# Softplus of the filter layer made two batches ahead, with modulus and positive part both taken on ScalarE

### What is the reference?

```python
def softplus_b(x):
    bx = BETA * x            # BETA = 0.5
    return jnp.where(bx > THRESHOLD, x, 1.0 / BETA * jnp.log1p(jnp.exp(jnp.minimum(bx, THRESHOLD))))
h = softplus_b(rbf @ W1 + b1) @ W2 + b2        # rbf: 50000 x 48
ef = (edge_f @ W3 + b3) @ W4 + b4              # edge_f: 50000 x 64
m = new_node[src] * h + ef
out = segment_sum(m, dst)
x = layernorm(x + out)
```

### What was edited?

The radial products, ScalarE's part and VectorE's part of the softplus of a batch move one step earlier. ScalarE takes modulus and positive part from `pZ`; VectorE adds the two parts in SBUF and no longer reads `pZ`. `low` has two buffers, `soft` three. radial(b) waits for ScalarE's positive part of batch b-1 instead of VectorE's sum.

```diff
-        low = sb(ctx, "low", [D, UK])
-        soft = sb(ctx, "soft", [D + 1, 2, UK])
+        low = sb(ctx, "low", [D, 2, UK])
+        soft = sb(ctx, "soft", [D + 1, 3, UK])
...
                 def radial(b):
                     pe.wait_ge(s_in[b % SB], 16 * U * (b // SB + 1))
                     if b:
-                        pe.wait_ge(s_soft, b)
+                        pe.wait_ge(s_relu, b)
...
-                for st in range(-1, WB + 1):
+                for st in range(-2, WB + 1):
                     if 0 <= st < WB:
                         filters(st)
                         keep_busy(pe, pF, busy, 3)
-                    if st + 1 < WB:
-                        radial(st + 1)
+                    if st + 2 < WB:
+                        radial(st + 2)
                     if 0 <= st - 1:
                         sums(st - 1)
                         keep_busy(pe, pF, busy, 3)
-                    if st + 1 < WB:
+                    if 0 <= st + 1 < WB:
                         features(st + 1)
                         keep_busy(pe, pF, busy, 3)
...
                 def softplus(b):
                     act.wait_ge(s_Z, b + 1)
-                    if b:
-                        act.wait_ge(s_soft, b)
-                    act.activation(low[:, :].rearrange("d (i e) -> d i e", i=2), pZ[:, :, 0:HK], ACT.Abs).then_inc(s_abs, 1)
+                    if b >= 2:
+                        act.wait_ge(s_soft, b - 1)
+                    lo = low[:, b % 2, :]
+                    act.activation(lo.rearrange("d (i e) -> d i e", i=2), pZ[:, :, 0:HK], ACT.Abs).then_inc(s_abs, 1)
+                    if b >= 3:
+                        act.wait_ge(s_H, b - 2)
+                    act.activation(soft[0:D, b % 3, :].rearrange("d (i e) -> d i e", i=2), pZ[:, :, 0:HK], ACT.Relu).then_inc(s_relu, 1)
                     act.wait_ge(s_abs, b + 1)
-                    act.activation(low[:, :], low[:, :], ACT.Exp, scale=-1.0).then_inc(s_exp, 1)
+                    act.activation(lo, lo, ACT.Exp, scale=-1.0).then_inc(s_exp, 1)
                     act.wait_ge(s_exp, b + 1)
-                    act.activation(low[:, :], low[:, :], ACT.Ln, bias=1.0).then_inc(s_ln, 1)
+                    act.activation(lo, lo, ACT.Ln, bias=1.0).then_inc(s_ln, 1)
...
                 def softplus(b):
                     dve.wait_ge(s_ln, b + 1)
-                    if b >= 2:
-                        dve.wait_ge(s_H, b - 1)
-                    dve.scalar_tensor_tensor(soft[0:D, b % 2, :].rearrange("d (i e) -> d i e", i=2), pZ[:, :, 0:HK], 0.0,
-                                             low[:, :].rearrange("d (i e) -> d i e", i=2), ALU.max, ALU.add).then_inc(s_soft, 1)
+                    dve.wait_ge(s_relu, b + 1)
+                    dve.tensor_tensor(soft[0:D, b % 3, :], soft[0:D, b % 3, :], low[:, b % 2, :], ALU.add).then_inc(s_soft, 1)
```

More of the change, by code:

```diff
@@ L1387, in window_filter @@
         names = ("s_w", "s_w34", "s_fold", "s_we", "s_one", "s_two", "s_v", "s_Z", "s_E", "s_H", "s_G", "s_soft", "s_used", "s_msg", "s_hot",
-                 "s_Gused", "s_rstd", "s_y", "s_mv", "s_out", "s_low", "s_exp", "s_ln", "s_var", "s_std", "s_ready")
+                 "s_Gused", "s_rstd", "s_y", "s_mv", "s_out", "s_low", "s_exp", "s_ln", "s_relu", "s_var", "s_std", "s_ready")
         (s_w, s_w34, s_fold, s_we, s_one, s_two, s_v, s_Z, s_E, s_H, s_G, s_soft, s_used, s_msg, s_hot,
-         s_Gused, s_rstd, s_y, s_mv, s_out, s_abs, s_exp, s_ln, s_var, s_lnv, s_scale) = (sem(ctx, n) for n in names)
+         s_Gused, s_rstd, s_y, s_mv, s_out, s_abs, s_exp, s_ln, s_relu, s_var, s_lnv, s_scale) = (sem(ctx, n) for n in names)
         s_in, s_left = ([sem(ctx, n) for _ in range(SB)] for n in ("s_in", "s_left"))
@@ L1470, in filters @@
                     for u in range(U):
-                        ins = pe.matmul(pH[b % 2][:, u * D:(u + 1) * D], soft[:, b % 2, u * K:(u + 1) * K], w2[:, :], start=True, stop=True)
+                        ins = pe.matmul(pH[b % 2][:, u * D:(u + 1) * D], soft[:, b % 3, u * K:(u + 1) * K], w2[:, :], start=True, stop=True)
                     ins.then_inc(s_H, 1)
@@ L1527, in normalise @@
                         act.dma_start(pair(g), y[:, :, :, :].rearrange("i h u d -> i (h u) d")).then_inc(s_out, 16)
-                for st in range(-1, WB + 5):
-                    if st + 1 < WB:
-                        softplus(st + 1)
+                for st in range(-2, WB + 5):
+                    if st + 2 < WB:
+                        softplus(st + 2)
                     if st % 2 and 0 <= (st - 3) // 2 < WB // 2:
```

### What did one profiled run look like?

The page is one execution under the profiler, slowest core; times in us unless marked ns, Lnnn a source line. Parts: engine busy times, 40 slices in busy tenths (PEclk is TensorE's granted clock), DMA queues, the critical chain, the costliest instruction groups (busy, mean ns, idle before and its releaser), DMA issues. The chain is left out here.

```text
span 5486.9 us, 73233 instructions
## 1 busy us (share of the span) xinstructions
PE 4573.5 (83%) x20178; PEld 3653.0 (67%) x20253; DVE 3648.1 (66%) x10281; ACT 1463.8 (27%) x3457; POOL 3138.4 (57%) x2805
## 2 busy tenths in 40 slices
PE   7929999889998899999577777598888888888882
PEld 4518999788887566666476676376666666666662
DVE  8854444477777455555477777347777777777786
ACT  0001111111111344444233333222322223222221
POOL 0017777666665555555377776336655565656643
PEclk9965555555555677788555555555555555555555
DMA  4033444333333333344234433211111111111110
GB/s 99 0 111 79 86 87 88 77 79 79 80 79 70 79 82 83 81 87 87 65 88 94 96 96 78 54 30 36 40 32 34 40 35 39 35 33 38 36 24 12
DMA packets 776393, 348.91 MB, mean 64 GB/s; under 512 B 664079, under 2 KB 723179, under 8 KB 773639
## 3 DMA queue, kind: packets, MB, share of 16 engines
q1 hardware_dynamic: 441027, 197.74, 14.8%
q0 software_dynamic: 82112, 84.18, 7.9%
q10 hardware_dynamic: 253000, 64.01, 5.3%
HBM read 255.81 MB, written 89.86 MB: 63 GB/s over the span
## 5 line engine op out<-in xcount | busy, mean ns | idle before, releaser
L1111 POOL DMA_INDIRECT rows<-scaled,w_src x1000 | 955.1, 955 | 408.7 <-issue 302.0
L1435 POOL DMA_INDIRECT rows<-x,w_src x500 | 475.3, 951 | 401.5 <-DVEq L1562 255.8
L1695 POOL DMA_INDIRECT rows<-x,w_src x500 | 563.3, 1127 | 208.0 <-issue 151.4
L2112 PE MATMUL pY<-wyv,rowsT 67*128 67x387 f32 x1000 | 663.8, 815 | 0.0
L2051 POOL DMA_INDIRECT rows<-x,w_src x500 | 557.7, 1115 | 142.6 <-issue 141.4
L2058 POOL TENSOR_TENSOR cen<-cen,gamma 100x1280 f32<-100x1280 f32 x75 | 253.5, 3380 | 646.1 <-DVE cen L2365 646.0
L2135 PE MATMUL pO<-vw,hot 128*100 128x192 f32 x1000 | 427.6, 529 | 70.0 <-DVE vw L2327 63.5
L1257 PE MATMUL pA<-hot,rows 128*64 128x100 f32 x2000 | 380.8, 376 | 76.4 <-DVE hot L1306 62.4
L2299 DVE TENSOR_TENSOR prod<-pY,xd 128x390 f32<-128x390 f32 x250 | 140.4, 562 | 442.1 <-ACT value L2197 442.1
L2112 PEld LDWEIGHTS pY<-wyv,rowsT 67*128 67x128 f32 x1000 | 315.4, 321 | 151.8 <-issue 138.3
L2136 PE MATMUL pO<-ws,xT 65*100 65x192 f32 x1000 | 406.8, 508 | 0.0
(11 more groups left out here) (288 smaller groups left out, 9049.6 us busy)
## 6 DMA issues: line engine op xcount, KB each, us to landing
hotT<-rel_rows SPq DMA_DIRECT2D x100, 500.0 KB
stackT<-in_edge_T_dram SPq DMA_DIRECT2D x500, 56.0 KB
rows<-x,w_src POOLq DMA_INDIRECT x1500, 3.2
rows<-scaled,w_src POOLq DMA_INDIRECT x1000
xin<-in_x_dram ACTq DMA_DIRECT2D x100, 125.0 KB
hidden<-y SPq DMA_DIRECT2D x100, 125.0 KB
scaled<-y SPq DMA_DIRECT2D x100, 125.0 KB
xin<-hidden ACTq DMA_DIRECT2D x100, 125.0 KB
```

Of the source, the lines that this page charges most:

```text
L1111: pool.indirect_dma_start(self.rows[:, h, u, 0:D], None, self.table, bass.IndirectOffsetOnAxis(ap=self.k.w_src[:, t:t + 1].bitcast(U32), a ...
L1435: pool.indirect_dma_start(rows[:, b % RB, u, :], None, x, bass.IndirectOffsetOnAxis(ap=k.w_src[:, t:t + 1].bitcast(U32), axis=0)).then_inc ...
L1695: pool.indirect_dma_start(rows[:, b % RB, u, :], None, x, bass.IndirectOffsetOnAxis(ap=k.w_src[:, t:t + 1].bitcast(U32), axis=0)).then_inc ...
L2112: ins = pe.matmul(pY[p % 2][:, i, 0:Y3 + HD], rowsT[:, t // Q % 2, t % Q, :], wyv[:, :], start=True, stop=True)
```

### How long did it take before?

| | us |
|---|---|
| time, median of 3 | 5497.77 (5484.13 to 5499.58) |
| profiled execution, its own time | 5492.27 |
| its span | 5486.9 |
| first to last `soft` operation of the filter layer | 1799.8 to 2667.5 |
| TensorE busy in the span | 4573.5 (83%) |
| VectorE busy | 3648.1 (66%) |
| ScalarE busy | 1463.8 (27%) |
| GpSimd busy | 3138.4 (57%) |

### What happened to the run time?

New time over old: 0.9618, so faster.

| | before | after |
|---|---|---|
| median, us | 5494.66 (4 runs, 5484.13 to 5499.58) | 5273.56 (4 runs, 5266.25 to 5300.5) |
| ratio | | 0.9618 (95%: 0.9587 to 0.965) |
| span of the profiled execution, us | 5486.9 | 5267.2 |
| first to last `soft` of VectorE, us | 867.7 | 635.9 |

Ratios are formed from undisturbed runs alone and need not equal the quotient of the medians.

What follows compares the result with a forecast made beforehand. The prediction took TensorE, paced by its clock, to bound the filter layer. Removing 66 waits of 0.53 us saved 35 us, 5497.8 to 5463; a slightly steadier clock made 5460 us likeliest, 8 times in 10 between 5370 and 5510.

Steps and rivals of the forecast that it cites:

- low-level steps unchanged: Filter layer at 1.2 GHz: about 33 steps of 12.07 us, with no wait for `soft`, were to stay as they were.
- The sum: Filter layer: 66 x 0.53 = 35 us less, so 5497.8 - 35 = 5463 us for the kernel.
- 0.53 us per high step: Filter layer at 2.4 GHz: TensorE's wait for `soft` goes in each of about 66 steps of 7.10 us, 35 us less.
- The risk: Filter layer: without its wait TensorE falls to 1.2 GHz more often; 17 moved steps give 5557 us; slower: 0.14.
- a moved step: Filter layer: a step moved from 2.4 to 1.2 GHz costs 12.07 - 6.57 = 5.5 us; seven would cancel the gain.

### Why was the forecast too small?

**What was right.** TensorE bounded the layer; at 2.4 GHz it stood idle 0.44 to 0.53 us per step for a VectorE pass (the one that finishes `soft`, the softplus) that came last in VectorE's step, and preparing the softplus two batches ahead removed that wait. The added ScalarE pass (measured 0.686 us, estimated 0.8) and VectorE's unchanged 0.82 us show no cost: with both of them and the old order the kernel took 1.0004 of the time before (0.9957 to 1.005).

**The step that failed: "low-level steps unchanged".** The sum took the 33 steps of 12.07 us at the 1.2 GHz level as given and counted only the wait in the other 66. In fact the idle time was what the clock fell for. Main cause of the outcome: without it TensorE holds 2.4 GHz from about 40 us after the start of the layer to its end, and nearly all the steps of 12.07 us become steps of 6.3 us. Shown by three runs: with the two-batch order alone the kernel took 5277.4 us, 0.9664 of the time before on that chip (0.9572 to 0.9755); with the division of work and the buffers alone the ratio was 1.0004; and with the order unchanged, the wait still there, but its idle time filled with two more products on constants whose result nobody reads, it took 5322.3 us, a ratio of 0.9762 (0.9679 to 0.9845), at a granted clock of 1.00. By the last, the larger part of the gain, 2.4 of 3.4% though the intervals overlap, comes from the clock and not from the wait itself.

**A term that was too small: 0.53 us per high step.** The step went from 7.10 and 7.03 us, in turn, to 6.3, some 0.75 us. The filter products load `soft` itself as their weights, so while TensorE waited for it this load could not run under the products before (it stood 0.93 to 1.03 us, the products 0.44 to 0.53):

```profile
2557.09 1.19 PEld L1471 LDWEIGHTS pH<-w,soft 65*128 65x128 f32 x10 [1.03 <-DVE soft L1569]
```

The products then took 1.33 us for 1.23, and they no longer began 0.17 us ahead of the modelled end of those before, as in the kernel after (there they start at 2206.68 us, and the bf16 products run to 2206.85). With the mended terms, and the mean high step of 7.06 us, which makes it about 65 high steps and 34 low ones: 65 x 0.75 + 34 x (12.07 - 6.31) = 49 + 196 = 245 us, less some 15 for the two and a half low steps at the start, is 230; measured were 231.8 between the first and the last addition.

**The risk was seen with the wrong sign.** The forecast named the clock as its strongest danger, falling more often once the wait was gone, and priced a moved step at 5.5 us. The price was near; the sign and the number, some 30 steps the other way, were not. The profile before held a hint, though no proof: all five falls of the clock came out of stretches in which TensorE idled for `soft` in each step. Which of the two it was, the wait or the clock's own course, only the run with the gap filled could tell.

**What stays open.** No run takes away the wait and keeps the idle time in a regular place. With two of the products on constants left out of each step in the new order, the idle time came in bursts when TensorE overtook GpSimd's gathers, and the clock fell with five of six of them (0.65 in the 5 us with 2.23 us idle, 0.50 after). The time to the first rise of the clock in the layer differed between executions, from 3 us in the run with the gap filled to 85 us with the order alone, and no run shows why; nor was it tried what sets the length of a low stretch.

### What carries over to other kernels?

Where the granted clock alternates in a stage that TensorE bounds, price an idle time of TensorE by the low-level steps it brings, not by its own length: here 0.5 us per step cost about 140 us of a layer of 868 us, besides the waits themselves (867.7 - 700.4 with the gap filled, less some 27 for an earlier first rise of the clock, which may be chance). A test that needs no new order is to fill the gap with products on constants; if the clock holds, move the producer of the waited-for data a step earlier, which also takes the wait away. Then look at the engine next in line: GpSimd's gathers, five of 1.26 us, leave hardly anything below the new step of 6.3 us.

### What did the runs show that was not expected?

In the kernel before the high clock lasted the same time each time. Windows of 1 us, those in which the clock changed:

```profile
1868.00:1869.00 1.00, 1.00 (x9) 0.88 (x9) 0.82 (x1) 0.50 (x2) 0.00 (x0) 0.88 0.18 33
1956.00:1957.00 1.00, 1.00 (x5) 0.45 (x4) 0.88 (x2) 0.00 (x0) 0.71 (x1) 0.99 0.78 173
2021.00:2022.00 1.00, 1.00 (x7) 1.00 (x7) 0.93 (x8) 1.00 (x4) 0.07 (x1) 0.58 0.21 33
2110.00:2111.00 1.00, 1.00 (x4) 0.24 (x2) 0.97 (x4) 0.00 (x0) 0.88 (x1) 0.79 0.79 187
2175.00:2176.00 1.00, 1.00 (x9) 1.00 (x10) 0.97 (x6) 0.80 (x3) 0.00 (x0) 0.78 0.14 33
2264.00:2265.00 1.00, 1.00 (x5) 0.42 (x3) 0.90 (x5) 0.32 (x1) 0.69 (x2) 0.59 0.78 186
2329.00:2330.00 1.00, 1.00 (x9) 0.76 (x9) 0.62 (x1) 0.28 (x1) 0.00 (x0) 0.98 0.15 25
2417.00:2418.00 1.00, 1.00 (x4) 0.27 (x2) 0.97 (x3) 0.00 (x0) 0.94 (x1) 0.89 0.79 173
2506.00:2507.00 1.00, 1.00 (x9) 1.00 (x9) 0.97 (x6) 0.89 (x3) 0.00 (x0) 0.74 0.19 33
2595.00:2596.00 1.00, 1.00 (x4) 0.27 (x3) 0.93 (x4) 0.09 (x1) 0.69 (x2) 0.64 0.83 195
```

A mean of 0.88 between the levels 0.50 and 1.00 is a rise after 0.24 of the 1 us, at 1868.24; worked out in this way the high stretches run from 1868.24 to 1956.98, 2021.84 to 2110.58, 2175.44 to 2264.18, 2329.04 to 2417.78 and 2506.52 to 2595.28, 88.7 us each. The low ones between them took 64.9 us three times and 88.7 us once. With the old order and the new division of work, where the steps are the same, six high stretches took 88.7 us too, and the low ones 17.1, 41.0 or 64.9. The filter products ahead of the first fall:

```profile
1939.99 1.33 PE L1471 MATMUL pH<-w,soft 65*128 65x64 f32 x10 [0.44 <-DVE soft L1569]
...
1947.09 1.33 PE L1471 MATMUL pH<-w,soft 65*128 65x64 f32 x10 [0.53 <-DVE soft L1569]
...
1954.11 1.33 PE L1471 MATMUL pH<-w,soft 65*128 65x64 f32 x10 [0.44 <-DVE soft L1569]
```

The idle times were the usual ones, no longer one among them, and so they were ahead of the other four falls. So a fall here needs no long gap, and the clock stands through a dozen short ones first. The Trainium skill ("TensorE: Matmul & The Clock Gate", section "HAM oscillation — how this bites in real kernels") tells of a kernel whose clock fell again and again for long DMA waits, and warns there of long idle times alone; this trace differs, and here the measurement decides. With the gap filled, a step of the same 7.07 us ran for nearly 700 us without a fall, so the length of the step alone does not bring it.
